# Six of layer 2's eight experts in products over both token chunks, and the normalisation applied by ScalarE

## The diff under test

Layer 2's first two calls become three rounds: experts 0 and 1 for chunk 0, experts 2 to 7 for both chunks together, experts 0 and 1 for chunk 1. In the joint round a group is one tile of 512 columns (both chunks) instead of two tiles of 256 columns; silu is one instruction over 512 columns; the sum of an expert is transposed in four pieces and added to both chunks. The own tokens' round takes experts 2 to 7, then 0 and 1. The expert done in rows is now expert 1 (of chunk 1's round and of the own one), with its weights loaded once more into a tile of their own. The normalisation is no longer applied by VectorE from mean and rstd: VectorE makes one small product, shift = -mean x rstd, and ScalarE applies scale and bias. All four engines have new orders of steps; of them the diff below shows TensorE's for layer 2.

```diff
-NORM_STEPS = [("stats", T), ("moments", T + 1), ("norm", T), ("split", 1)]
+NORM_STEPS = [("stats", T), ("moments", T + 1), ("shift", 1), ("split", 1)]
 W1_TILES, W1_PARTS = 2 * H1 // W1_PIECES, 2
 
-LAST = E - 1
-WHOLE_CALLS1 = (1, 2)
-SPLIT_G1 = [LAST * G1 // E if j in WHOLE_CALLS1 else G1 for j in range(CALLS1)]
-LOW_POOL = (1, 3, 5, 7, 9, 11, 13)
-DOWN1_V = [(g, part) for g in range(G1) for part in ("hi", "lo") if part == "hi" or g not in LOW_POOL]
+FIRST = (0, 1)
+BOTH = tuple(e for e in range(E) if e not in FIRST)
+LAST = FIRST[-1]
+ROUNDS = [((0,), FIRST), ((0, 1), BOTH), ((1,), FIRST), ((0,), BOTH + FIRST)]
+OWN_ROUND = len(ROUNDS) - 1
+NORM_OF_ROUND = [NORM_OF_CALL[4], NORM_OF_CALL[5], None, NORM_OF_CALL[6]]
+CALL_OF_ROUND = [4, 5, None, 6]
+GROUPS = [len(chunks) * len(experts) * Q1 // 2 for chunks, experts in ROUNDS]
+GROUP_AT = [sum(GROUPS[:j]) for j in range(len(ROUNDS))]
+SUM_AT = [sum(len(experts) for _, experts in ROUNDS[:j]) for j in range(len(ROUNDS))]
+ROUND_OF = [(j, g) for j, count in enumerate(GROUPS) for g in range(count)]
+ROUND_OF_SUM = [(j, q) for j, (_, experts) in enumerate(ROUNDS) for q in range(len(experts))]
+IN_ROWS = (2, OWN_ROUND)
+SPLIT_G1 = [count - Q1 // 2 if j in IN_ROWS else count for j, count in enumerate(GROUPS)]
...
+    up0.3:5-6 down0.2:5 up0.3:7-8 down0.3:0-1 up0.3:9-10 norm.6:0 down0.3:2 up1.0:0-1 down0.3:3 up1.0:2-3 down1.0:0
+    down0.3:4-5 route.4:0 down1.0:1-3 norm.7:0 sum1.0:0 up1.1:0-1 route.5:0 up1.1:2-3 down1.1:0 up1.1:4-5 down1.1:1
+    up1.1:6-7 down1.1:2 up1.1:8-9 down1.1:3-5 sum1.0:1 up1.1:10 down1.1:6 up1.1:11 down1.1:7 up1.1:12-13 down1.1:8-9
+    up1.1:14-15 down1.1:10-12 up1.1:16-17 down1.1:13 sum1.1:0 up1.1:18-19 down1.1:14 up1.1:20 sum1.1:1 down1.1:15-17
+    up1.1:21 down1.1:18 sum1.1:2 up1.1:22-23 down1.1:19-20 sum1.1:3 up1.2:0-1 down1.1:21-23 sum1.1:4 down1.2:0 up1.2:2
+    sum1.1:5 down1.2:1 norm.8:0 up1.2:3 sum1.2:0 fire.0:0-1 down1.2:2-3 norm.9:0 fire.1:0-1 idle.1:0 look.0:0 idle.1:1
+    idle.2:0-3 look.0:1-7 idle.2:4 look.0:8-9 idle.3:0-4 idle.4:0-1 norm.10:0 idle.4:2 up1.3:0-1 route.6:0 up1.3:2-3
...
+        def added_before(X):
+
+            return sum(T * len(ROUNDS[j][0]) for j, _ in ROUND_OF_SUM[:X])
+
+        def chunk_done(c):
+
+            return added_before(SUM_AT[3]) if c else added_before(SUM_AT[2]) - T
...
-            return chunk(c), m_x, T * E * (n - 7)
+            return chunk(c), m_x, chunk_done(c)
...
-            elif step == "norm":
+            elif step == "shift":
                 dve.wait_ge(norms[c]["gpsimd"], n // HALVES + 1)
-                for t in range(T):
-                    nc.vector.tensor_scalar(xn[:, c, t, :], src[:, t, :], mom[:, c, t, 0:1], rstd[:, c, t:t + 1],
-                                            ALU.subtract, ALU.mult).then_inc(done, 1)
+                nc.vector.scalar_tensor_tensor(out=shift[:, c, :], in0=mom[:, c, :, 0], scalar=-1.0, in1=rstd[:, c, :],
+                                               op0=ALU.mult, op1=ALU.mult).then_inc(done, 1)
...
+            if k == 0:
+                src = norm_source(n)[0]
+                act.wait_ge(norms[c]["vector"], norm_before(n) + NORM_V["shift"])
+                for t in range(T):
+                    nc.scalar.activation(xn[:, c, t, :], src[:, t, :], ACT.Identity, scale=rstd[:, c, t:t + 1],
+                                         bias=shift[:, c, t:t + 1]).then_inc(norms[c]["applied"], 1)
                 return
...
+        def joint(j):
+
+            return len(ROUNDS[j][0]) == HALVES
+
+        def expert_place(j, g):
+
+            return g // Q1 if joint(j) else g // (Q1 // 2)
+
+        def tiles_of(j, g):
+
+            low = ROUNDS[j][1][expert_place(j, g)] * Q1
+            return [low + g % Q1] if joint(j) else [low + 2 * (g % (Q1 // 2)) + k for k in range(2)]
...
+        def tokens_of(j, w):
+
+            return w[:, :, :].rearrange("p c n -> p (c n)") if joint(j) else w[:, ROUNDS[j][0][0], :]
...
+        def columns(j, rows_, k):
+
+            return rows_[:, :] if joint(j) else half_of(rows_, k)
+
         def up1_tensor(pe, j, g):
-            G, c = G1 * j + g, norm_chunk(NORM_OF_CALL[CALLS0 + j])
-            n = NORM_OF_CALL[CALLS0 + j]
+            G, n = GROUP_AT[j] + g, NORM_OF_ROUND[j]
+            xh, xl = tokens_of(j, xT_hi), tokens_of(j, xT_lo)
             if G == 0:
 
                 pe.wait_ge(f_hp, H0 * CALLS0)
-            need(pe, m_silu, 2 * (G - 1))
-            for k in range(2):
-                t = 2 * g + k
-                if j == 0:
+            need(pe, m_silu, G - 1)
+            for k, t in enumerate(tiles_of(j, g)):
+                if j < 2:
                     wait_w1(pe, t)
-                up = half_of(UP[G % 2], k), w1_hi[:, t, :], w1_lo[:, t, :], xT_hi[:, c, :], xT_lo[:, c, :]
-                last = mm3_turned(pe, n, *up) if t == 0 else mm3(*up)
+                up = columns(j, UP[G % 2], k), w1_hi[:, t, :], w1_lo[:, t, :], xh, xl
+                last = mm3_turned(pe, n, *up) if g == k == 0 and n is not None else mm3(*up)
             last.then_inc(m_up, 1)
 
         def up1_scalar(act, j, g):
-            G = G1 * j + g
+            G = GROUP_AT[j] + g
             act.wait_ge(m_up, G + 1)
             if G >= HIDS:
                 wait_low(act, G - HIDS)
             else:
                 act.wait_ge(f_down, G0 * CALLS0 - HIDS + G + 1)
-            for k in range(2):
-                t = 2 * g + k
-                nc.scalar.activation(half_of(hid[:, G % HIDS, :], k), half_of(UP[G % 2], k), ACT.Silu,
-                                     bias=cols[:, t:t + 1]).then_inc(m_silu, 1)
+            for k, t in enumerate(tiles_of(j, g)):
+                last = nc.scalar.activation(columns(j, hid[:, G % HIDS, :], k), columns(j, UP[G % 2], k), ACT.Silu,
+                                            bias=cols[:, t:t + 1])
+            last.then_inc(m_silu, 1)
...
-                    w2 = raw1[:, (W1_PIECES - 1) % W1_RING, t % Q1 * P:(t % Q1 + 1) * P]
+                pe.wait_ge(m_silu, G + 1)
+                pe.wait_ge(last_in, 16)
+                for k, t in enumerate(tiles):
                     for q in range(T):
-                        last = mm(half_of(Y1[X % 2], 0)[:, cut(q)], half_of(hid[:, G % HIDS, :], k)[:, cut(q)], w2,
+                        last = mm(half_of(Y1[X % 2], 0)[:, cut(q)], half_of(hid[:, G % HIDS, :], k)[:, cut(q)], w2_last[:, t % Q1, :],
                                   t % Q1 == 0 and q == 0, t % Q1 == Q1 - 1 and q == T - 1)
                 last.then_inc(m_down, 1)
                 return
             wait_low(pe, G)
-            for k in range(2):
-                t = 2 * g + k
-                if j == 0:
+            for k, t in enumerate(tiles):
+                if j < 2:
                     wait_w1(pe, H1 + t)
-                last = mm3(half_of(Y1[X % 2], 0), w1_hi[:, H1 + t, :], w1_lo[:, H1 + t, :],
-                           half_of(h_hi[:, G % RING, :], k), half_of(h_lo[:, G % RING, :], k), t % Q1 == 0, t % Q1 == Q1 - 1)
+                y = Y1[X % 2][:, :] if joint(j) else half_of(Y1[X % 2], 0)
+                last = mm3(y, w1_hi[:, H1 + t, :], w1_lo[:, H1 + t, :], columns(j, h_hi[:, G % RING, :], k),
+                           columns(j, h_lo[:, G % RING, :], k), t % Q1 == 0, t % Q1 == Q1 - 1)
...
+            X, e, w = SUM_AT[j] + q, ROUNDS[j][1][q], W * len(ROUNDS[j][0])
+            act.wait_ge(m_down, summed_groups(j, q))
             need(act, m_turn, sums_before(X - 1))
-            nc.scalar.activation(y_buf[:, X % 2, :], half_of(Y1[X % 2], 0), ACT.Identity, bias=cols[:, H1 + e:H1 + e + 1],
+            nc.scalar.activation(y_buf[:, X % 2, 0:w], Y1[X % 2][:, 0:w], ACT.Identity, bias=cols[:, H1 + e:H1 + e + 1],
                                  scale=0.25).then_inc(m_y, 1)
 
-        def sum1_tensor(pe, j, e):
-            X = E * j + e
+        def sum1_tensor(pe, j, q):
+            X = SUM_AT[j] + q
             if X == 0:
                 pe.wait_ge(f_h, G0 * CALLS0)
-            need(pe, m_x, T * X)
+            need(pe, m_x, added_before(X))
             pe.wait_ge(m_y, sums_before(X + 1))
-            for t in range(T):
-                last = nc.tensor.transpose(half_of(SPREAD, 0)[:, cut(t)], y_buf[:, X % 2, cut(t)], ident)
+            for t in range(T * len(ROUNDS[j][0])):
+                last = nc.tensor.transpose(SPREAD[:, cut(t)], y_buf[:, X % 2, cut(t)], ident)
             last.then_inc(m_turn, 1)
 
...
+            for n, c in enumerate(ROUNDS[j][0]):
+                rows_ = x_own if j == OWN_ROUND else chunk(c)
+                y = half_of(Y1[X % 2], 0) if in_rows(X) else half_of(SPREAD, n)
+                for t in range(T):
+                    gate = last_gate[:, c, t:t + 1] if in_rows(X) else gate_of[:, c, t, e:e + 1]
+                    nc.vector.scalar_tensor_tensor(out=rows_[:, t, :], in0=y[:, cut(t)], scalar=gate, in1=rows_[:, t, :],
```

(29 more changed lines are left out.)

135 lines of the change are left out of this document (77 added, 58 removed).

## The program it belongs to

```python
# x: 128 features; 8 experts, hidden size 512, the two best gates per token
gate_probs = softmax(flat_x @ gate_w + gate_b)
topk_w, topk_idx = top_k(gate_probs, 2)
topk_w = topk_w / maximum(topk_w.sum(-1, keepdims=True), 1e-09)
comb = zeros((T, 8)).at[arange(T)[:, None], topk_idx].add(topk_w)
h = silu(einsum('td,edh->eth', flat_x, w1) + b1[:, None, :])
y = einsum('eth,ehd->etd', h, w2) + b2[:, None, :]
flat_out = einsum('etd,te->td', y, comb)
...
x = x + 0.5 * ffn0(layernorm(x))
x = x + attention0(layernorm(x))
x = x + 0.5 * ffn0(layernorm(x))
x = x + 0.5 * ffn1(layernorm(x))          # layer 2, all 512 tokens
x = x + spiking_attention(layernorm(x))
x = x + 0.5 * ffn1(layernorm(x))          # layer 2, own 256 tokens
```

## The kernel as it stood

| what | value |
|---|---|
| time, median of 3 runs | 196.03 us (196.01 to 196.03) |
| the profiled execution's own time | 195.42 us |
| its span in the profile, slowest core | 193.6 us (cores 193.1 to 193.6) |
| granted TensorE clock | 0.998 to 1.0 |
| busy: PE, weight loads | 188.0 us (97%), 177.2 us (92%) |
| busy: VectorE, ScalarE, GpSimd | 147.3 us (76%), 95.2 us (49%), 77.8 us (40%) |
| chain that ended last | PE 94%, VectorE 2% |

### One profiled run, no edit

The page is one execution under the profiler, slowest core; times in us unless marked ns, Lnnn a source line. Parts: engine busy times, 40 slices in busy tenths (PEclk is TensorE's granted clock), DMA queues, the critical chain, the costliest instruction groups (busy, mean ns, idle before and its releaser), DMA issues.

```text
span 193.6 us, 4360 instructions; the slowest of 8 cores (193.1 to 193.6 us)
## 1 busy us (share of the span) xinstructions
PE 188.0 (97%) x1542; PEld 177.2 (92%) x1542; DVE 147.3 (76%) x460; ACT 95.2 (49%) x265; POOL 77.8 (40%) x94
## 2 busy tenths in 40 slices
...
DMA packets 5383, 9.20 MB, mean 48 GB/s; under 512 B 754, under 2 KB 2162, under 8 KB 5362
## 3 DMA queue, kind: packets, MB, share of 16 engines
...
## 4 chain that ended last, share of the span: by engine, by line
PE 94%; DVE 2%; issue 1%; POOL 1%; ACT 0%; DVEq 0%; POOLq 0%
PE bank L411 89%; PE bank L1333 3%; PE bank L559 1%; PE bank L626 0%; DVE x_own L1366 0%; POOL rstd L460 0%; ACT gw L1077 0%; DVE x_own L1348 0%; PE bank L751 0%; PE bank L554 0%; PE bank L548 0%; DVE fired L1087 0%; DVE stats L501 0%; PE bank L769 0%; DVE x_own L1107 0%
## 5 line engine op out<-in xcount | busy, mean ns | idle before, releaser
L411 PE MATMUL bank<-xT_hi,w_hi 128*128 128x256 f32 x162 | 49.0, 302 | 0.0
L1265 ACT ACTIVATE hid<-bank,cols 128x256 f32<-128x256 f32 x96 | 38.6, 475 | 18.5 <-PE bank L411 18.3
L411 PE MATMUL bank<-xT_lo,w_hi 128*128 128x256 f32 x162 | 45.6, 281 | 0.0
L411 PE MATMUL bank<-xT_hi,w_lo 128*128 128x256 f32 x162 | 45.5, 281 | 0.0
L1284 POOL TENSOR_TENSOR h_lo<-hid,h_hi 128x512 fp32r<-128x512 f32 x21 | 30.8, 1467 | 35.5 <-DVE h_hi L1274 35.5
L411 PEld LDWEIGHTS bank<-xT_hi,w_hi 128*128 128x128 f32 x162 | 30.6, 189 | 0.2 <-issue 0.2
L411 PEld LDWEIGHTS bank<-xT_hi,w_lo 128*128 128x128 f32 x162 | 30.7, 190 | 0.0
L411 PEld LDWEIGHTS bank<-xT_lo,w_hi 128*128 128x128 f32 x162 | 30.5, 188 | 0.0
L411 PE MATMUL bank<-idle_rows 128*128 128x256 bf16 x209 | 28.6, 289 | 1.2 <-POOL idle_rows L1585 1.1
L1159 ACT ACTIVATE s_buf<-bank 128x256 f32<-128x256 f32 x44 | 16.9, 384 | 25.9 <-PE bank L411 25.6
L1274 DVE CAST h_hi<-hid 128x512 fp32r<-128x512 f32 x44 | 22.9, 528 | 7.7 <-PE bank L411 4.3
...
## 6 DMA issues: line engine op xcount, KB each, us to landing
...
```

Of the source, the lines that this page charges most:

```text
L411: return nc.tensor.matmul(dst, lhsT, rhs, start=start, stop=stop)
L1265: nc.scalar.activation(half_of(hid[:, G % HIDS, :], k), half_of(UP[G % 2], k), ACT.Silu, bias=cols[:, t:t + 1]).then_inc(m_silu, 1)
```

## Expected

TensorE was taken to bound the kernel in layer 2; -2.4 (wide products) + 0.35 (last normalisation) + 0.2 (first) + 0.5 (new waits) gave -1.3 us: 194.7 us, range 193.0 to 196.6 us; faster 0.72, same 0.11, slower 0.17.

## Measured

The kernel now needs 2.9% more time.

The changed kernel takes 201.82 us (median of 4 runs, 201.56 to 202.21) against 196.02 us for the kernel before on the same chip: 5.8 us slower, ratio 1.029 with a 95% interval of 1.028 to 1.031.

What follows compares the result with a forecast made beforehand.

Steps and rivals of the forecast that it cites:

- TensorE bounds the kernel, so its work and its waits set the time: From 105.6 to 149.4 us TensorE is busy throughout, so layer-2 products set the time and other engines' savings there are hidden.
- 144 wide products save 1.9 to 3.2 us: Layer 2, experts 2 to 7: 144 pairs of products become one of 512 columns each, saving 1.9 to 3.2 us, taken as 2.4.
- The last normalisation gets 0.35 us longer: Last normalisation, where nothing fills: small VectorE step, hand-over and two ScalarE passes replace 0.36 us of VectorE, some 0.35 us more.
- The other normalisations are covered by other work, except the first: Normalisations before the last: only the first was given a loss, 0.2 us; the others got no term.
- The joint rounds bring 0.5 us of new waits: Layer 2: second expert group awaits chunk 1's normalisation, and chunk 0's spike chain runs nearer the attention; 0.5 us allowed.
- The way to the slower side: Layer 2: 512-column products keep 0.238 us; two hand-overs and the spike chain each open 0.5 us or more; 197.2 us; slower 0.17.

## Review

### Why the prediction was wrong

The forecast was 194.7 us, a gain of 1.3 us; the kernel takes 201.8 us, a loss of 5.8 us. The runs split it: ScalarE's normalisation alone, in the old orders, makes 198.05 us (+2.0); with the new orders ahead of layer 2 it is 200.7 us (+2.6 more); with the joint rounds and the orders that go with them 201.8 us (+1.1 more). The second of these kernels has a wait of 0.4 us where old and new orders meet, which the changed kernel has not, so the two later parts may be nearer 2.2 and 1.5 us. The main cause is ScalarE's way of normalising together with the new orders ahead of layer 2: 4.3 to 4.7 of the 5.8 us stand without the joint rounds, and those orders are the largest single part. They also cost 2.6 us or more between two kernels in which VectorE normalises (201.1 and 203.7 us), though not in the same way: with VectorE only 1.0 us of it is seen on cores that kept their clock. The shares hold in this sequence only: in the new orders ScalarE's way is 1.9 us better than VectorE's.

Most of the loss is not the clock's. Cores whose granted clock was 0.997 or more took 193.6 us before (mean over all executions), 195.0 us with ScalarE's normalisation alone, 197.2 us with the new orders too and 197.9 us in the changed kernel: 4.4 us longer. How the orders' share divides was not run apart. The traces show 0.5 us of it in the first 34 us (in the mean of eight cores), with hardly a recorded wait, and on a core at full clock 1.2 us of waits for normalised rows, 0.4 of them the one where the orders meet; the rest of it is open.

- *TensorE bounds the kernel, so its work and its waits set the time.* Right, and it is how all the losses came about.
- *144 wide products save 1.9 to 3.2 us.* The term was mis-sized. It took 0.107 us of a 256-column product for columns and 0.012 us as a fixed part that is paid once in a wide one, 0.213 + 0.012 = 0.225 us; with the fixed part hidden altogether it would by the same figures be 0.213 us, not the 0.216 us of the forecast. The wide products start 0.232 us apart: the excess over one column per cycle grew from 0.012 to 0.019 us with the columns. With every wide product split in two again, layer 2 got 0.91 us longer, so that is what the width gives. The idle products' 0.109 us, from which the fixed part seemed separable, are bf16, and the layer's are fp32r. The Trainium skill ("TensorE: Matmul & The Clock Gate", "Wait — 56ns, not 53.3ns?") has a warm product at N / 2.4 GHz and about 2.5 ns more, 215.7 ns for 512 columns. The bf16 products' 0.109 us for 256 agree with that rule; the fp32r ones here, at 0.232 us, do not.
- *The last normalisation gets 0.35 us longer.* Nearly right in sum: from the end of the power to the next product it went from 1.0 to 1.47 us. The size of one step was wrong: ScalarE's pass was taken at 0.29 us from a copy of the same shape, but a pass with scale and bias from SBUF takes 0.485 us, 0.89 us for both.
- *The other normalisations are covered by other work, except the first.* This step failed worst: these normalisations were put at nothing. From the end of the power, GpSimd's step, to the normalised rows it takes 0.6 to 1.2 us by VectorE before and 1.1 to 2.0 us by ScalarE in the changed kernel. In the old orders TensorE still had products enough to cover them, but ScalarE's passes held up its other work: at one of them TensorE waited 0.4 us for a silu behind them, and layer 2 got 0.6 us longer. In the new orders it stood still at three of them, 0.34, 0.44 and 0.60 us on a core at full clock. The small step of VectorE in that way takes 0.16 us alone. At the first two of the three GpSimd's weight split starts beside it, where the new orders put it, and it takes 0.68 and 0.73 us. At the second of them the split began 0.02 to 0.04 us ahead of the small step on six cores, and TensorE waited 0.4 us or more; on the other two it began with the step or just behind, the step took 0.16 us, and TensorE did not wait. The Trainium skill ("GPSIMD Engine Reference", "1. Specifications") says that GpSimd's path to SBUF is shared with VectorE, with contention for instructions that have two SBUF inputs, as this step has; the trace agrees, 0.16 against up to 0.75 us.
- *The clock was left out.* After the wait of 0.34 us at the fifth normalisation five of eight cores ran 3.4 us at 1.2 GHz, 1.7 us lost each, and the slowest core sets the time. With 0.65 us of idle products in that wait no core lost clock there, and the time fell from 201.8 to 200.8 us. So the clock is 1.0 us or more of the loss, and here it followed from the wait, though three cores with the same wait kept theirs.
- *The joint rounds bring 0.5 us of new waits.* Right in kind, too small. TensorE waits 0.6 us for chunk 1's normalisation ahead of the joint round (the third of the waits above), 0.35 us more for its transposed rows, and 1.3 us instead of 0.45 us at chunk 1's spike chain, the steps with which the spiking attention starts, since chunk 0 now ends beside chunk 1 and both chains are on VectorE. Between the last normalisation ahead of layer 2 and that chain the kernel takes 57.2 us, without 0.9 us of products moved there from ahead of it, where the one before took 55.4, in spite of the 0.9 us that the width gives. Undoing the rounds gave 1.1 us back and not 1.8, as in the kernel without them ScalarE's normalisation costs 0.6 us in the same stretch too. Moving VectorE's sum ahead of the other chunk's steps cut the wait from 1.3 to 0.5 us and gave nothing: 1.05 us came back behind it.
- *The way to the slower side* was named with the right ends (wide products with little or no gain, waits between rounds, a crowded spike chain), but with a time of 197.2 us. It was a forecast of the rounds; 4.3 to 4.7 of the 5.8 us arise without them.
